# Router logits folded into the attention matmuls, and the front of a depool and mixture-of-experts kernel re-ordered

### What does this kernel compute?

```python
# stage 1, for each of 4 batches
x = x + xattn(layernorm(x), ctx, lens)        # lens: where each of 154 patches ends
def xattn(e, patch, lens):
    h = rmsnorm(e, g_res) @ W_in.T + b_in     # W_in 256 x 256
    hp = rmsnorm(patch, g_init)[..., :256]    # rms over 512, 256 kept
    s = decaying_scan(hp)                     # along the patches
    return s[plug] + h                        # plug: the patch of each row
# stage 2, over all 4096 rows
xf = layernorm(x)
logits = clip(xf @ Wr)                        # Wr 256 x 8
top_v, top_i = top_k(logits, 2); top_p = softmax(top_v)
# rows go to slots of their experts in order of arrival, 1280 slots each
x = x + sum over the two of top_p * W2[e] @ (silu(W1[e] @ xf) * (W3[e] @ xf))
```

### What does the change do?

- The logits are no longer computed from the normalised rows. Wr, less its column means, and W_in times it are put beside W_in (`wiT` grows from 256 to 273 columns, the table by 9), so that the attention matmuls give the logits and the row means as well; the second transposes, their copies (`copy_f`) and `route` are gone. VectorE copies the 17 extra columns (`lx`) and finishes the logits in `scale2`.
- The second variance is taken by ScalarE (`spread`: Square with an accumulated sum) in place of bn_stats on VectorE. All rows of the second normalisation are ScalarE's (the last four tiles were VectorE's).
- ScalarE copies the counts from PSUM to bf16 in SBUF, and VectorE compares those; the ramp `iota_s` is f16. The one-hot tiles of `mark` have the slot as their last dimension.
- The loops run over 16 pairs in one sequence; `place` comes one pair after `choose`, and offsets accumulate in PSUM in place of a running sum.
- The preparation has additional small matmuls (cxT, p_mean, p_m, p_w8), and the small loads are issued by ScalarE.

```diff
...
@@ -90,9 +90,15 @@
     TILES = [n // P for _, n in CHUNKS]
     ROW = D + E
     ZR = CHUNKS[FIRST][1] // P
+    PREP = (2 * 2 * P + 3 * 2 * P + KD * D + P + 2 * DG + B * (P + NQ - P) + 2 * P + (1 + 2 + 2 + 2 + 1 + 4) * 2 * B
+            + B * KD * NQ + 2 * B * (D + E + 1))
     MID = T // 2
     KJ = TOP_K * J
     TAIL = 32
+    NM = E + 1
+    NV = D + NM
+    NW = NV + E
+    NQE = P + NQB
     PW = 1024
     NPIECE = 3 * D * F // (P * PW)
     UPS = 4
...
+        iota_k = se("iota_k", [P, P, KJ], F16)
         hT = se("hT", [P, 2, 2, KD, P])
-        fT = se("fT", [P, 2, 2, KD, P])
         ge = se("ge", [P, 2, S], BF16)
-        zeros = se("zeros", [P, ZR * D])
-        iota_s = se("iota_s", [P, S])
+        iota_s = se("iota_s", [P, S], F16)
+        cnt = se("cnt", [P, 2, 512], BF16)
         ones = se("ones", [P, P])
         before = se("before", [P, P], BF16)
         ones_b = se("ones_b", [P, P], BF16)
...
+
+        def p_x(g):
+            if g < PAIRS:
+                return ps[:, 6:8, :]
+            return ps[:, 2:4, :] if g % 2 else ps[:, 0:2, :]
+
         p_g = [ps[:, 2 * i, :] for i in range(2)]
         p_u = [ps[:, 2 * i + 1, :] for i in range(2)]
         p_xt = [ps[:, 4 + k, :] for k in range(KD)]
...
         def mark(eng, b):
 
-            def along(x, n):
-                return x.unsqueeze(2).to_broadcast([P, KJ, n])
+            def over(x, n):
+                return x.unsqueeze(1).to_broadcast([P, n, KJ])
 
             lo, by_id = hot_lo[b % 2], hot_id[b % 2]
-            eng.tensor_tensor(lo[:, :, :], iota_h[:, :].unsqueeze(1).to_broadcast([P, KJ, P]),
-                              along(at[:, b, 0, :], P), ALU.is_equal).then_inc(hot_ready, 1)
-            eng.tensor_tensor(by_id[:, :, :], iota_h[:, 0:ET].unsqueeze(1).to_broadcast([P, KJ, ET]),
-                              along(at[:, b, 1, :], ET), ALU.is_equal).then_inc(hot_ready, 1)
+            eng.tensor_tensor(lo[:, :, :], iota_k[:, :, :], over(at[:, b, 0, :], P), ALU.is_equal)\
+               .then_inc(hot_ready, 1)
+            eng.tensor_tensor(by_id[:, :, :], iota_k[:, 0:ET, :], over(at[:, b, 1, :], ET), ALU.is_equal)\
+               .then_inc(hot_ready, 1)
             eng.wait_ge(hot_ready, 3 * b + 2)
-            by_k = by_id[:, :, :].rearrange("p (k j) c -> p k j c", k=TOP_K)
+            by_k = by_id[:, :, :].rearrange("p c (k j) -> p c k j", k=TOP_K)
             eng.tensor_tensor(by_k, by_k,
-                              token_v[:, b, :].unsqueeze(1).unsqueeze(3).to_broadcast([P, TOP_K, J, ET]),
+                              token_v[:, b, :].unsqueeze(1).unsqueeze(1).to_broadcast([P, ET, TOP_K, J]),
                               ALU.mult).then_inc(hot_ready, 1)
 
...
             def scatter_first(b):
                 pool.wait_ge(sidx_ready, b + 1)
-                pool.wait_ge(xf_ready, J * (b + 1) if b + 1 < B else J * B - J // 2)
-                if b + 1 == B:
-                    pool.wait_ge(xf_rest_ready, J // 2)
                 for j in range(J):
+                    pool.wait_ge(xf_ready, b * J + j + 1)
                     pool.indirect_dma_start(
                         first_slots, bass.IndirectOffsetOnAxis(ap=first_at[:, b, j:j + 1], axis=0),
                         hn[:, b * J + j, :], None, bounds_check=CHUNKS[FIRST][1] - 1, oob_is_err=False,
...
+            def copy_counts(b):
+
+                act.wait_ge(cnt_done, b + 1)
+                if b:
+                    act.wait_ge(onehot_ready, 2 * b)
+                act.activation(cnt[:, :, :], p_cnt, ACT.Copy).then_inc(cnt_read, 1)
+
+            def normalise1(g):
+
+                act.wait_ge(n1_ready, g // PAIRS + 1)
+                for j in (2 * g, 2 * g + 1):
+                    act.activation(hn[:, j, :], xs[:, j, :], ACT.Identity,
+                                   bias=n1[:, j:j + 1], scale=s1[:, j:j + 1]).then_inc(hx_ready, 1)
+
+            def copy_h(g):
+                act.wait_ge(t_done, g + 1)
+                if g >= 2:
+                    act.wait_ge(x1_done, g - 1)
+                act.activation(hT[:, g % 2, :, :, :], p_t[g % 2], ACT.Copy).then_inc(hT_ready, 1)
+
+            def spread(g):
+
+                act.wait_ge(m2_ready, g + 1)
+                for i in range(2):
+                    j = 2 * g + i
+                    act.activation(hn[:, j, :], xs[:, j, :], ACT.Square, bias=m2[:, j:j + 1],
+                                   accum_out=dev2[:, j:j + 1]).then_inc(squared, 1)
+
+            def normalise2(b, tiles):
+
+                act.wait_ge(norm_ready, b + 1)
                 for j in (b * J + t for t in tiles):
                     act.activation(hn[:, j, :], xs[:, j, :], ACT.Identity,
-                                   bias=n1[:, j:j + 1], scale=s1[:, j:j + 1]).then_inc(hx_ready, 1)
...
+            def root2(b):
+                act.wait_ge(var_ready, b + 1)
...
-                copy_f(b - 1, 0)
-                copy_f(b - 1, 1)
-                if b + 1 < B:
+            copy_h(1)
+            normalise1(2)
+            normalise1(3)
+
+            G = PAIRS * B
+            for g in range(G):
+                b, m = g // PAIRS, g % PAIRS
+                if g + 2 < G:
+                    copy_h(g + 2)
+                if g + 1 < B:
+                    table_high(g + 1)
+                    copy_counts(g + 1)
+                    if g == 0:
+                        root1(1)
+                    table_middle(g + 1)
+                if g + 3 == G - PAIRS:
+                    act.wait_ge(filled, 16)
+                if g >= 1 and g + 3 < G:
+                    normalise1(g + 3)
+                if g:
+                    spread(g - 1)
+                if b + 1 < B and b and m == 0:
                     root1(b + 1)
-                copy_h(b, 3)
-                normalise1(b + 1, range(0, 4))
-                copy_f(b - 1, 2)
-                normalise1(b + 1, range(4, 6))
-                copy_f(b - 1, 3)
-                normalise1(b + 1, range(6, 8))
-            norm(B - 1)
-            for m in range(PAIRS):
-                copy_f(B - 1, m)
+                if b and m == 1:
+                    root2(b - 1)
+                if b and m >= 2:
+                    normalise2(b - 1, range(3 * (m - 2), 3 * (m - 1)))
+                if b >= 2 and m == 0:
+                    normalise2(b - 2, range(6, J))
+            spread(G - 1)
+            root2(B - 1)
+            normalise2(B - 2, range(6, J))
+            normalise2(B - 1, range(J))
...
                     mm = pe.transpose(p_wiT[:, k, c * P:(c + 1) * P], wi[:, c, k * P:(k + 1) * P], idn)
             mm.then_inc(wiT_done, 1)
-            pe.wait_ge(diag_ready, 1)
-            for h in range(2):
-                n = B // 2
-                mm = pe.matmul(p_bc[:, h * n:(h + 1) * n, :].rearrange("p b q -> p (b q)"), ones[:, :],
-                               diag[:, h * n:(h + 1) * n, :, :].rearrange("p b a q -> p (b a q)"),
-                               start=True, stop=True)
-            mm.then_inc(bc_done, 1)
+            pe.wait_ge(wrx_ready, 1)
+            for k in range(KD):
+                for c in range(KD):
+                    pe.matmul(p_m[:, k, :], wi[:, c, k * P:(k + 1) * P], wrx[:, c, :], start=(c == 0), stop=(c == KD - 1))
+            for k in range(KD):
+                mm = pe.matmul(p_b, bcol[:, k:k + 1], wrx[:, k, :], start=(k == 0), stop=(k == KD - 1))
+            mm.then_inc(m_done, 1)
+            pe.wait_ge(gwr_ready, 1)
+            pe.wait_ge(cxt_read, B)
+            for a, n in ((0, P), (1, NQB)):
+                for b in range(B):
+                    for c in range(KD):
+                        mm = pe.matmul(p_w8[0:n, a, b, :], cxT[:, b, c, a * P:a * P + n], gwr[:, c, :],
+                                       start=(c == 0), stop=(c == KD - 1))
+                mm.then_inc(w8_done, 1)
...
+            def attend(g):
+
+                b, m = g // PAIRS, g % PAIRS
+                pe.wait_ge(hT_ready, g + 1)
+                if g < PAIRS:
+                    if g:
+                        pe.wait_ge(x1_ready, g)
+                        pe.wait_ge(lx_ready, g)
+                else:
+                    if g == PAIRS:
+                        pe.wait_ge(cnt_read, B)
+                        pe.wait_ge(tr_ready, B)
+                    pe.wait_ge(x1_ready, g - 1)
+                    pe.wait_ge(lx_ready, g - 1)
                 for i in range(2):
-                    o = p_x[m % 2][:, i, :]
-                    for k in range(KD):
-                        pe.matmul(o, hT[:, m % 2, i, k, :], wiT[:, k, :], start=(k == 0), stop=False)
+                    o = p_x(g)[:, i, :]
+                    pe.matmul(o[:, 0:NW], hT[:, g % 2, i, 0, :], wiT[:, 0, :], start=True, stop=False)
+                    if m == 0 and i == 0:
+                        pe.wait_ge(onehot_ready, 2 * (b + 1))
+                        pe.wait_ge(table_ready, 2 * (b + 1))
```

(233 more changed lines are left out.)

365 lines of the change are left out of this document (142 added, 223 removed).

### What does the profiler show before the change?

How to read it: one execution, slowest core, us unless ns; L and a number is a source line. 1 busy time by engine, 2 the same in 40 slices (tenths; PEclk the granted TensorE clock), 3 DMA queues, 4 the chain that set the end, 5 groups by cost and what they waited for, 6 DMA issues and landing times. The chain is left out here.

```text
span 769.3 us, 11683 instructions
## 1 busy us (share of the span) xinstructions
PE 702.6 (91%) x3812; PEld 608.3 (79%) x3813; DVE 465.3 (60%) x945; ACT 281.8 (37%) x585; POOL 376.5 (49%) x347
## 2 busy tenths in 40 slices
PE   2697997677899999999999999999999999999994
PEld 1355886676788998889789988988999789889883
DVE  7759698693446644557556447456574466465572
ACT  3633664132234332523434225235233334242260
POOL 5516055466541754137648440657465317566552
PEclk9589899588999999999999999999999999999998
DMA  7601322407212231132142220422422232221110
GB/s 247 243 1 55 110 87 103 128 5 249 69 58 75 93 117 62 29 143 97 62 149 90 81 65 3 164 95 53 163 95 77 36 122 82 76 36 43 55 34 26
DMA packets 38553, 68.80 MB, mean 89 GB/s; under 512 B 12685, under 2 KB 25876, under 8 KB 37500
## 3 DMA queue, kind: packets, MB, share of 16 engines
q1 hardware_dynamic: 25324, 40.34, 14.9%
q0 software_dynamic: 13200, 28.10, 12.6%
HBM read 53.13 MB, written 23.59 MB: 100 GB/s over the span
## 5 line engine op out<-in xcount | busy, mean ns | idle before, releaser
L822 ACT ACTIVATE sg<-ps 128x384 f32<-128x384 f32 (+3 forms) x160 | 83.7, 523 | 330.3 <-PE ps L1023 330.3
L641 POOL DMA_INDIRECT out_dram<-part,put x80 | 81.6, 1020 | 236.7 <-DVE part L1438 214.7
L1057 PE MATMUL ps<-w_use,act_h 128*128 128x512 f32 (+1 forms) x536 | 194.6, 403 | 2.4 <-DVE act_l L1405 1.6
L1417 DVE TENSOR_TENSOR hm<-sg,ps 128x384 f32<-128x384 f32 (+3 forms) x160 | 95.1, 595 | 161.3 <-ACT sg L822 159.0
L1059 PE MATMUL ps<-w_use,act_l 128*128 128x256 f32 (+1 forms) x536 | 151.6, 283 | 0.0
L1021 PE MATMUL ps<-xl_short,w_use 128*128 128x384 f32 (+2 forms) x384 | 127.4, 332 | 7.2 <-DVE hm L1417 3.2
L1022 PE MATMUL ps<-xh_short,w_use 128*128 128x384 f32 (+2 forms) x384 | 126.1, 328 | 0.0
L1023 PE MATMUL ps<-xh_short,w_use 128*128 128x384 f32 (+2 forms) x384 | 126.1, 328 | 0.0
L1057 PEld LDWEIGHTS ps<-w_use,act_h 128*128 128x128 f32 (+1 forms) x536 | 100.9, 188 | 28.6 <-issue 4.1
L1405 DVE TENSOR_TENSOR act_l<-hm,act_h 128x384 fp32r<-128x384 f32 (+3 forms) x160 | 121.0, 756 | 1.5
L1021 PE MATMUL ps<-xl_long,w_use 128*128 128x512 f32 x256 | 101.6, 397 | 2.6 <-PEq L1075 1.8
(11 more groups left out here) (211 smaller groups left out, 895.6 us busy)
## 6 DMA issues: line engine op xcount, KB each, us to landing
stage_up<-in_L_ffn_W_dram SPq DMA_DIRECT2D x34, 512.0 KB, 5.3
stage_down<-in_L_ffn_W_dram SPq DMA_DIRECT2D x14, 512.0 KB, 4.6
xs<-in_x_dram SPq DMA_DIRECT2D x4, 1024.0 KB, 11.0
out_dram<-xs SPq DMA_DIRECT2D x4, 1024.0 KB, 4.0
token_rows<-hn SPq DMA_DIRECT2D x4, 1024.0 KB, 6.8
rows<-token_rows,take POOLq DMA_INDIRECT x83, 2.8
part<-out_dram,put POOLq DMA_INDIRECT x80, 2.8
out_dram<-part,put POOLq DMA_INDIRECT x80, 2.4
```

The lines of the kernel that those rows point to most:

```text
L641: pool.indirect_dma_start(out_rows, bass.IndirectOffsetOnAxis(ap=put[:, at_col:at_col + 1], axis=0), part[c][:, t, :], None, bounds_check= ...
L822: act.activation(sg[f % 2][:, 0:n], p_g[f % 2][:, 0:n], ACT.Silu).then_inc(sg_ready, 1)
L1057: pe.matmul(p_y[t % 2][0:m, :], act_h[:, f, ts], w2_use[:, f, :, :].rearrange("p h d -> p (h d)"), start=(f == 0), stop=False)
L1417: dve.tensor_tensor(hm[f % 2][:, 0:n], sg[f % 2][:, 0:n], p_u[f % 2][:, 0:n], ALU.mult)\
```

### What were the times without the change?

| | us |
|---|---|
| time before, median of 3 | 771.32 (771.14 to 773.14) |
| the profiled execution's own time | 771.03 |
| its span | 769.3 |

### What was predicted before the run?

The front sets when the expert loop, which keeps TensorE busy, can begin. Pairs 9 us less, tail 10 us less and first batch 1 us less make 20 us off 771.3: 751 us, between 743 and 762.

### Faster or slower?

The edit cost 0.93% of the run time.

The changed kernel took 780.19 us in the median of four runs (776.34 to 781.33), the kernel before 772.23 us beside it: a ratio of 1.0093, with a 95% interval of 1.0052 to 1.0134. It is slower, by 8 us; 751 us were forecast. The profiled execution is the shortest of the four, 776.34 us, so its trace shows 5.2 us of the 8 us in the span.

A forecast was written before the change was run, and what follows sets the result against it.

The forecast's parts named there:

- Faster pairs, 5.4 us to 4.6 us: Twelve pairs of batches 2 to 4: VectorE and ScalarE need about 4.6 us a pair, some 55.7 us; 9 us less.
- The first batch "about as long, say 1 us less": Preparation and first batch: the extra preparation eats what the later second depool gives, say 1 us less.
- The tail 10 us shorter: Last residual to first expert matmul: no transposes or logits between, some 16 us in place of 26.4 us.
- ScalarE as the brake, the strongest way to the other side: Rival in the pairs: ScalarE's queued squares and normalisations set 6.2 us a pair, time 777 us; slower had 0.05.
- The loop loses what the front loses, one for one: Expert loop: it keeps TensorE busy, so what the front loses the kernel loses almost one for one.

### Why was the prediction wrong?

The outcome has two causes. The one that a run of its own shows is the order of TensorE's work: with the two slot-table steps moved out of the sequence of pairs and nothing else altered, the kernel takes 769.7 us in place of 780.2 us, 0.3% faster than the kernel before it (ratio 0.9969, 0.9951 to 0.9987). The other is a preparation that ends 13.2 us later than before; with three of VectorE's steps put ahead of its wait for the small loads as well, the kernel takes 766.4 us. In the trace the late preparation is the larger: of the 25 us between the sum of the prediction and the profiled 776.3 us, 14.5 us stand ahead of the pairs, 8 us in them and 2.3 us in the expert loop.

- **Faster pairs, 5.4 us to 4.6 us: wrong, and the nearness of a later figure is luck.** The prediction took VectorE for the busiest engine, summed what VectorE and ScalarE do in a pair, 4.6 us each by its estimate, and took that for the pace. The pairs of batches 2 to 4 took 63.7 us in place of 55.7 us. VectorE's work came to 3.8 us a pair and ScalarE's to 3.3 us, both less than the estimate, so the work was not what held the pairs. TensorE, which the sum left out and which had been busy longest in the pairs before (56.8 us, VectorE 55.5 us), had received two more steps there: at the tenth and the fourteenth pair it builds a slot table from one-hots of VectorE, work that stood behind the last pair before. It stood idle for 5.1 us at the first of them, waiting for the one-hots, ran 16 matmuls in 2.66 and 2.64 us, and its attention matmuls behind each started at half rate (granted clock 0.52 and 0.54). VectorE's next residuals came 5.9 and 6.3 us late. With those steps behind the last pair the twelve pairs took 55.2 us. That is within 1% of the forecast, but by another sum: VectorE was busy for 45.9 us of it and ScalarE for 39.2 us, and the rest is waits between the engines, which the prediction had put at nothing. This is one step that failed: no price was put on the new place of the slot-table steps, nor on any wait.
- **The first batch "about as long, say 1 us less": wrong, by 14.5 us.** The added small matmuls were noticed and set off against one depool less ahead of the first residual. What counted was when depool can start: 38.2 us in place of 25.1 us. TensorE gets the last of the small loads at 19.7 us, where it had them at 13.3 us. Before, SyncE issued them ahead of the megabytes of x; now ScalarE issues them, the last at 4.3 us, while SyncE starts on x at 3.0 us. VectorE waits for them for 7.3 us with independent work behind the wait; then follow in its fixed order copies, comparisons, a statistic of x and the scaling of the patches, 17 us, some of it at a fraction of its usual speed in a stretch in which GpSimd is busy (two comparisons together 3.73 us, 0.88 us when they were put earlier). From depool on, the first batch takes as long as before (40.8 and 40.4 us). This is the other step that failed, and the larger: the preparation was set off against a depool and its waits were not followed. With the slot-table steps out of the way, three steps put into the idle time brought depool 4.9 us forward and the time 3.4 us down. A further 1.5 us of depool, from scaling the first batch's patches earlier, went with 1.8 us of time, which is not clear of noise. In that last kernel depool starts 11.8 us after the small loads, as long as in the kernel before (11.7 us), so the 6.9 us of lateness that remain equal the lateness of these loads. That another issue of the loads would give them back was not tested.
- **The tail 10 us shorter: right.** From the last residual to the first expert matmul 16.8 us, forecast 16 us. TensorE waits 3.4 us there for the first slots' rows; their read starts at 151.1 us, behind scatters for which GpSimd had waited 9.1 us for ScalarE's second normalisation of the third batch.
- **ScalarE as the brake, the strongest way to the other side: wrong mechanism, near the time.** It was given 777 us. ScalarE's squares took 22 us with their accumulator reads, forecast 19 us, but ScalarE waited 19.5 us for VectorE before them, and with the slot tables moved the pace was 4.6 us a pair with all of ScalarE's work in place. That its 777 us lie close to the 780 us is luck.
- **The loop loses what the front loses, one for one: not quite.** With the changed front the rest of the span took 614.7 to 616.2 us in six traces, against 612.8 us in the one of the kernel before. A wait of TensorE for VectorE's first results in the first expert, 0.9 us before, is 3.0 to 4.3 us in the six, while the wait for the rows ahead of it is shorter (3.3 to 4.7 us, 5.7 us before). How much of the 2 us comes from this was not tested.

The range ended at 762 us, 18 us short. It allowed for terms being mis-sized, not for one of them changing sign (the preparation) and another all but vanishing (the pairs); a chance of 0.92 was given for a sum in which one engine's order was never walked through.

### What carries over to other kernels?

When a change moves steps between stages, walk each engine's program in its order, and for each step that was moved ask which other engine releases it and what stands behind it; the pace of a loop is set by the latest such release as much as by the busiest engine. The start of the front counts too: here a first depool 4.9 us earlier made the kernel 3.4 us faster, and an engine waiting on a load with independent work behind the wait is time given away. A pace that comes out as forecast does not confirm the sum behind it: compare the busy time of each engine in that stretch with the terms. A cheaper layout for one engine (VectorE's `mark`, 2.9 us in place of 5.3 us) has to be read on the other side too, where TensorE's 16 matmuls from it took 2.66 us in place of 0.75 us at the full granted clock; here that cost no time, as TensorE would have waited for rows behind them.

### What did the runs show of the hardware?

**The slot-table matmuls from the new layout take the same time at either clock.** In the old layout, with the operands contiguous, 16 of them took 1.23 us at a granted clock of 0.50 (1.2 GHz) and 0.75 us at 1.00 (2.4 GHz), both in the kernel before. In the new layout, where the elements of an operand lie 32 bytes apart, they took 2.66 us at 0.50 and 2.64 us at 1.00. Windows of the changed kernel over its first two (window, us, busy of each engine, granted clock, DMA):

```profile
110.40:112.80 2.40, 2.40 (x16) 2.32 (x17) 0.75 (x4) 1.20 (x5) 1.79 (x3) 0.50 1.00 324
129.70:132.00 2.30, 2.30 (x16) 2.23 (x17) 0.73 (x4) 1.88 (x7) 1.71 (x2) 1.00 0.38 121
```

So the array's clock does not set the time there; that the reading of the operands does is inferred from the layout being all that differs. The Trainium skill, page "SBUF — State Buffer", section "Door 1: The DMA port swizzle", describes 16-byte lines in SBUF, where each access that crosses to a new line pays a penalty; at 32 bytes a step every element does, and the trace agrees in direction.

**The clock fell after the slow matmuls as well as after idling.** Before the first slot table TensorE was idle for 5.1 us, and its clock was 0.50 from 110.4 us; at the second it had hardly idled (129.6 us), the 16 slow matmuls ran at 1.00, and the window behind them shows 0.54:

```profile
132.20:135.00 2.80, 2.80 (x11) 2.00 (x10) 0.00 (x0) 0.00 (x0) 2.19 (x3) 0.54 0.83 260
```

**VectorE is slow beside GpSimd's splits of the weights (22 to 33 us).** Two scalings of patches (`wcx`) took 0.87 us after these splits in the changed kernel and 3.67 us beside them with three of VectorE's steps put ahead of its wait; started just as the splits began they took 1.65 us. GpSimd's work itself was left as it was in all runs. The Trainium skill, page "SBUF — State Buffer", section "Who interferes with whom", says that a VectorE instruction with two inputs in SBUF contends with a GpSimd instruction that reads SBUF; `wcx` has two such inputs (`cx` and `g_bc`), and the traces agree.

**An operation of the unchanged expert loop became slower.** Between 200 and 760 us VectorE's `act_l` step of 128x384 (64 times) takes 0.96 us before and 1.09 us after. The same 1.09 us stand in the traces of all five experiments. TensorE waited 1.6 us in all for this operation in both kernels, so no more of its waits end there than before; why it is slower was not tested.
